# The rounding copy of the projected query and key parts, on VectorE instead of ScalarE

### What does this kernel compute?

```python
q = (x @ Wq).reshape(B, S, H, dk)          # x is layer-normed, 16 x 512 x 128
k = (x @ Wk).reshape(B, S, H, dk)
v = (x @ Wv).reshape(B, S, H, dv)
scores = einsum('bqhd,bkhd->bhqk', q / sqrt(dk), k) + causal_mask
attn = softmax(scores, axis=-1)
out = einsum('bhqk,bkhd->bqhd', attn, v).reshape(B, S, H * dv)
x1 = x + (x + out @ Wo)      # then: experts (top 2 of 8), attention b, experts
```

### Which lines change?

For parts 2 to 15 of each lane, VectorE rounds the part out of PSUM with a `tensor_copy` and then subtracts; ScalarE no longer takes part. The subtraction waits for the copy by a semaphore of its own, counted from part 2. Parts 0 and 1 keep the old division of labour. TensorE's stream is unchanged and waits for `qa_split` as before.

```diff
@@
-        qa_psum, qa_ready, qa_split = sems("qa_psum"), sems("qa_ready"), sems("qa_split")
+        qa_psum, qa_ready, qa_split, part_rounded = sems("qa_psum"), sems("qa_ready"), sems("qa_split"), sems("part_rounded")
@@ ScalarE, step_a
-                if n % TILES == 1 and n // TILES + 2 < HEADS_A:
-                    keep_part(l, n // TILES + 2)
@@ VectorE
+            def round_and_split_part(l, c):
+
+                dve.wait_ge(qa_psum[l], c + 1)
+                nc.vector.tensor_copy(part_hi(l, c), part_bank(l, c)[:, :]).then_inc(part_rounded[l], 1)
+                dve.wait_ge(part_rounded[l], c - 1)
+                nc.vector.tensor_tensor(part_lo(l, c), part_bank(l, c)[:, :], part_hi(l, c).bitcast(f32), ALU.subtract).then_inc(qa_split[l], 1)
+
@@ VectorE, step_a
                 if n % TILES == 1 and n // TILES + 2 < HEADS_A:
-                    split_part(l, n // TILES + 2)
+                    round_and_split_part(l, n // TILES + 2)
```

### What did one profiled run look like?

The page is one execution under the profiler, slowest core; times in us unless marked ns, Lnnn a source line. Parts: engine busy times, 40 slices in busy tenths (PEclk is TensorE's granted clock), DMA queues, the critical chain, the costliest instruction groups (busy, mean ns, idle before and its releaser), DMA issues.

```text
span 423.8 us, 9034 instructions; the slowest of 8 cores (420.7 to 423.8 us)
## 1 busy us (share of the span) xinstructions
PE 383.0 (90%) x2868; PEld 283.0 (67%) x2868; DVE 248.0 (59%) x985; ACT 267.1 (63%) x692; POOL 196.2 (46%) x315
## 2 busy tenths in 40 slices
PE   1599998999999999999899757999999999996996
PEld 1466665566656655666788735887787877864885
DVE  1866744543554445430358776877686776834684
ACT  1368987988888888884036432676575675662364
POOL 1623433433343434441000339999799798640000
PEclk9999999999999999999999996999999999998699
DMA  7710000000000000000000028203000000000001
GB/s 168 208 39 2 0 2 2 1 2 0 2 2 1 3 2 0 2 1 2 2 0 2 1 57 183 61 23 79 2 3 2 1 3 1 2 2 2 1 2 50
DMA packets 10990, 9.68 MB, mean 23 GB/s; under 512 B 2336, under 2 KB 8384, under 8 KB 10944
## 3 DMA queue, kind: packets, MB, share of 16 engines
q1 hardware_dynamic: 9600, 8.25, 8.0%
q10 hardware_dynamic: 1344, 0.85, 0.8%
HBM read 4.38 MB, written 0.52 MB: 12 GB/s over the span
## 4 chain that ended last, share of the span: by engine, by line
PE 72%; DVE 7%; ACT 7%; issue 6%; POOL 5%; DMA 2%; SPq 0%; DVEq 0%; POOLq 0%; ACTq 0%
PE R L1192 13%; PE O L1078 9%; PE R L1181 7%; PE R L1113 7%; PE O L1156 7%; PE R L1098 7%; ACT units L555 4%; PE O L970 3%; PE O L1143 3%; PE O L972 2%; PE O L971 2%; POOL units L419 2%; DMA tokens<-in 2%; PE O L1008 2%; PE R L970 2%
## 5 line engine op out<-in xcount | busy, mean ns | idle before, releaser
L419 POOL TENSOR_SCALAR units<-units,inverse_sum 128x128 f32<-128x128 f32 (+3 forms) x128 | 67.8, 535 | 107.7 <-DVE inverse_sum L816 107.7
L825 DVE CUSTOM_DVE_ANT_0 units<-R,causal 128x128 f32<-128x128 f32 (+3 forms) x128 | 61.3, 480 | 82.0 <-issue 71.2
L582 ACT ACTIVATE probs_t<-R 128x512 f32<-128x512 f32 x128 | 75.5, 600 | 51.9 <-PE R L1192 46.4
L879 DVE CUSTOM_DVE_ANT_0 units<-R,decay 128x512 f32<-128x512 f32 x128 | 85.6, 691 | 34.8 <-issue 29.7
L428 POOL TENSOR_SCALAR units<-units,max_b 128x512 f32<-128x512 f32 x128 | 87.7, 703 | 16.0 <-DVE max_b L879 15.7
L1192 PE MATMUL R<-ident,units 128*128 128x128 f32 x512 | 77.7, 275 | 1.8 <-DVE max_b L879 1.4
L555 ACT ACTIVATE units<-units,neg_max 128x128 f32<-128x128 f32 (+3 forms) x128 | 72.9, 570 | 5.0 <-DVE neg_max L825 5.0
L1192 PEld LDWEIGHTS R<-ident,units 128*128 128x128 f32 x512 | 63.2, 142 | 12.6 <-issue 4.4
L1181 PE MATMUL R<-k_pad,parts 128*128 128x512 f32 x128 | 62.2, 493 | 4.3 <-POOL k_pad L409 4.3
L547 ACT ACTIVATE probs_t<-R 128x128 f32<-128x128 f32 (+3 forms) x128 | 55.7, 440 | 4.3 <-PE R L1113 4.3
L1113 PE MATMUL R<-ident,units 128*128 128x128 f32 x320 | 53.8, 288 | 4.8 <-POOL units L419 2.7
(11 more groups left out here) (135 smaller groups left out, 557.9 us busy)
## 6 DMA issues: line engine op xcount, KB each, us to landing
parts<-heads_a SPq DMA_DIRECT2D x32, 128.0 KB, 2.4
heads_a<-in SPq DMA_DIRECT2D x2, 512.0 KB, 9.2
tokens<-in SPq DMA_DIRECT2D x2, 256.0 KB, 6.8
probs_t<-in ACTq DMA_DIRECT2D x2, 256.0 KB, 6.7
probs_t<-in SPq DMA_DIRECT2D x2, 256.0 KB, 9.4
wo_sb<-in SPq DMA_DIRECT2D x1, 512.0 KB, 10.6
out<-tokens SPq DMA_DIRECT2D x4, 128.0 KB, 1.9
decay<-in SPq DMA_DIRECT2D x1, 448.0 KB, 6.7
```

The costliest lines, as they stand in the source:

```text
L419: nc.gpsimd.tensor_scalar(probs_a[l][:, m % P_SLOTS[A], 0:cols], probs_a[l][:, m % P_SLOTS[A], 0:cols], inverse_sum[l][:, m:m + 1], 1.0, A ...
L582: nc.scalar.activation(probs_tb[l][:, t // 2 % PT_SLOTS_B, :, P * (i % 2):P * (i % 2) + P], turned_bank(l, B, t)[:, :].rearrange("p (j q) ...
L825: nc.vector.tensor_tensor_reduce(out=probs_a[l][:, n % P_SLOTS[A], 0:cols], in0=scores_bank(l, n)[:, 0:cols], in1=causal[:, SEQ - cols:SEQ ...
L879: nc.vector.tensor_tensor_reduce(out=logits_b[l][:, e % P_SLOTS[B], :], in0=scores_bank(l, e)[:, :], in1=decay[:, first:first + SEQ], scal ...
```

### How long did it take before?

| | before |
|---|---|
| median of 3 executions | 425.18 us (425.15 to 426.43) |
| the profiled execution, slowest core of eight | 425.79 us |
| its span from first to last instruction | 423.8 us |
| TensorE matmul busy | 383.0 us (90%) |
| ScalarE (ACT) busy | 267.1 us (63%) |
| VectorE (DVE) busy | 248.0 us (59%) |
| GpSimd (POOL) busy | 196.2 us (46%) |
| granted clock of that core, as a share of full speed | 0.974 |

### Faster or slower?

Run time went up by 3.1%.

| | before | after |
|---|---|---|
| median | 425.43 us (425.15 to 426.43, 4 executions) | 439.26 us (436.89 to 440.19, 4 executions) |
| ratio after / before | | 1.0312, 95% interval 1.0268 to 1.0357 |
| the profiled execution | 425.79 us, span 423.8 | 436.89 us, span 434.9 |
| TensorE matmul busy | 383.0 us | 381.3 us |
| ScalarE busy | 267.1 us | 257.1 us |

The kernel became 3.1% slower, 13.8 us. The prediction had 4.3 us, in a range of 425.0 to 433.5 us. In some executions of any kernel here the cores of one die show a lower granted clock and take longer (441.60 us once for the kernel before, 454.98 and 482.45 us for one experiment), and no ratio in this document uses them.

A forecast was written before the change was run, and what follows sets the result against it. TensorE was taken to set the pace in most of the causal attention; 7.8 us lost in about 12 blocks, less 3 to 3.5 us given back by ScalarE, net about 4.3 us slower: 429.5 us, range 425.0 to 433.5 us.

The forecast's parts named there:

- The main cause: Causal attention blocks: lane 0's copy on VectorE pushes back lane 1's reciprocal, GpSimd's scaling and the transposes by its own length.
- 12 exposed blocks: Causal attention: in about 12 of the 14 blocks the hand-over is exposed, 12 x 0.65 = 7.8 us lost.
- The step that failed: Blocks near 40 us and near 72 us: ScalarE sets the time and gives back 3 to 3.5 us in all.
- Lane 1's copy delays only what the 2.30 us of products cover: Attention blocks, read at 104 us: lane 1's copy hides behind TensorE's 2.30 us of products; no loss counted for it.
- The count of blocks: Causal attention: 28 copies of 0.60 us leave ScalarE for VectorE, two in each of 14 blocks.
- The prediction's way to a faster kernel: ScalarE holds up more blocks: 8 give 2 x 0.49 us, 4 us lost, near 421.3 us; chance of faster 0.13.

### Why was the prediction wrong?

Measured was 439.26 us, 3.1% and 13.8 us over before (425.43); predicted were 429.5 us, 4.3 us over: 7.8 us lost by a delay in 12 blocks, less 3 to 3.5 us given back by ScalarE. A block is four steps of both lanes. To measure it, the first attention was cut into 16 intervals, each from the start of lane 0's scores reduction in one block to the same in the next, on VectorE; the rounding copies lie in the first 15.

- **The main cause was named rightly.** VectorE works its instructions off in order, and lane 0's rounding copy stands between the scores and lane 1's reciprocal, which releases GpSimd's scaling and that TensorE's transposes. The reciprocal moved from 0.95 to 1.67 us behind the start of the reduction. With all 28 copies still on VectorE, but lane 0's copy and subtraction moved ahead of lane 0's reduction, the kernel took 421.65 us instead of 439.26: the whole loss hangs on the place. Of the 3.7 us by which this kernel is faster than the one before, 1.4 us came alone from moving lane 0's subtraction in the kernel before (423.64 against 425.07). With only lane 0's parts rounded on VectorE it took 435.58 us, with only lane 1's 427.69.
- **In-order queues.** In the trace of the change lane 1's reciprocal ran at 116.28 us, although the row sum that it needs had been out since 112.33. The Trainium skill, "TensorE: Matmul & The Clock Gate", section "Architectural detail: the array is 16× 32×32, not 1× 128×128", calls the queues of ScalarE and VectorE strict FIFO. The trace agrees.
- **The delay of one block came out near.** The prediction took 0.65 us for the copy and 12 exposed blocks, 7.8 us. The copy measured 0.685 us, the delay 0.73 us per interval on average, and intervals 4 to 14 alone lost 8.0 us. The delay matches the distance from the start of the copy to the start of the subtraction that waits for it, 0.72 us. The count of 12 was too low: lane 0's copy was exposed in the first three intervals as well, where the prediction had ScalarE set the time.
- **The copy's length.** The copy took 0.685 us. The Trainium skill, "VectorE: DVE Perf Modes", section "The TRN2 errata — SBUF-src ops pay a fixed extra latency per instruction", has a row for VectorE from PSUM to SBUF, 120 cycles and one for each element at 0.96 GHz; an estimate from that page is 0.66 us for 512 elements. The trace is near it, 0.03 us longer, and the measurement decides.
- **The step that failed: "In two or three blocks, those near 40 us and near 72 us, ScalarE sets the time and gives back two copies of about 0.5 us on the chain, ... some 3 to 3.5 us in all."** It gave back 1.1 us at most. At the same clock the first three intervals became 3.0 us longer instead, and the two around 72 us 1.0 us longer. A kernel in which ScalarE made the copies as well, with VectorE's stream as changed, took 438.24 and 439.40 us, the time of the change. Its attention stretch was 1.1 us longer, of which 0.6 us lay in the one interval near 72 us and nothing in the second and third, near 40 us. The chain of waits names the longest way only. After the change it ran through VectorE near 40 us; that this way had been hardly shorter already before is my inference, and was not measured by itself. With all copies on VectorE and lane 0's pair out of the way, the second and third interval still took 7.2 and 8.9 us, against 7.1 and 9.0 before, so there was little to gain there; but lane 1's copies, which delay these blocks too, were on VectorE in that kernel.
- **"Lane 1's copy delays only what the 2.30 us of products cover"** holds only from the blocks on in which those products exist, interval 4. In the first blocks TensorE has only short work at that place, and both copies were exposed: at the same clock lane 1's copies alone on VectorE cost about 1.1 us in intervals 1 to 3, lane 0's alone about 2.0 and both 3.0. In intervals 4 to 14 lane 1's copies alone cost 0.6 us of 118.9. The prediction read a block at 104 us and took it for all of them.
- **The clock took a share of the early loss on most cores, but hardly of the time of the slowest.** On one core TensorE was busy for 1.59 of 3 us, and then its granted clock fell to 1.2 GHz for some 3 us; such a fall came on all eight cores between 29 and 44 us, before on two. Such a stretch cost 1.3 to 1.5 us (22.6 and 22.8 us for the first three intervals on the two cores before, 21.3 on the other six). The slowest core of the profiled execution before was one of those two, so it had paid for it already.
- **The count of blocks was off by one.** The lanes are one block apart: lane 0's first part and lane 1's last stand alone, and 13 blocks, not 14, hold both.
- **The prediction's way to a faster kernel fell.** It had the kernel at 421.3 us, because ScalarE holds up more blocks than the chain shows. The opposite held: it held up fewer.
- **What stays open.** The profiled executions lie 11.1 us apart (425.79 and 436.89 us), and on their slowest cores the attention stretch between the marks grew by 11.0 us. The profiled execution of the change was the fastest of its four; the others took 439.25 to 440.19 us, and the 2.4 to 3.3 us between it and them lie in no trace. How the exposed copies divide between the waits of the first three intervals was read from the chain and not tested by itself.

### What carries over to other kernels?

Before an instruction is moved to a less busy engine, look at what stands behind it in that engine's stream and who waits for it: here a copy of 0.69 us ahead of a reciprocal of 0.15 us cost 0.73 us a block, and the same copy ahead of the reduction, where the engine waited for the scores anyway, cost nothing (421.65 us, against 439.26 with the copy behind the reduction). A stretch in which the chain of waits runs through the engine to be relieved is a promise only if the next longest way is clearly shorter: here 28 copies of 0.60 us taken off ScalarE gave back 1.1 us at most. And read the first blocks of a pipeline by themselves: what covers a delay in the steady blocks may not exist there yet. When single intervals are compared, look at the granted clock of each core in them, and compare cores in the same condition.

### What did the runs show of the hardware?

VectorE's rounding copy of 128x512 float32 from PSUM took 0.685 us (0.684 to 0.690), as long as the subtraction with its second operand in SBUF (0.692 us); ScalarE's took 0.597 us at the same place. A copy and the subtraction that reads its result, with a semaphore between them, started 0.72 us apart, 0.03 us more than the copy's length. The reciprocal behind such a subtraction, whose own wait had long been met, started 0.60 us behind it (105.71 to 106.31 us, and 115.68 to 116.28). A stretch of some 3 us at a granted clock of 0.50 in the first attention lengthened it by 1.3 to 1.6 us, core against core of the same kernel.
